# Score stage of an attention and ternary feed-forward kernel: one list of places, six banks in a ring, the mask on TensorE, fp32 weight loads

**Profile.** The page is one execution under the profiler, slowest core; times in us unless marked ns, Lnnn a source line. Parts: engine busy times, 40 slices in busy tenths (PEclk is TensorE's granted clock), DMA queues, the critical chain, the costliest instruction groups (busy, mean ns, idle before and its releaser), DMA issues.

```text
span 2830.9 us, 34627 instructions; the slowest of 8 cores (2822.0 to 2830.9 us)
## 1 busy us (share of the span) xinstructions
PE 2663.9 (94%) x12762; PEld 1231.1 (43%) x12762; DVE 1303.3 (46%) x2179; ACT 722.4 (26%) x1389; POOL 249.7 (9%) x211
## 2 busy tenths in 40 slices
PE   4989997778899989999999999999999999999999
PEld 2444443334344434444444444444444444444444
DVE  4466648477878953342433424324243242422423
ACT  0356652223334303112031120311203112021120
POOL 0001110000001500101001010010100101001000
PEclk9999999789999999999999999999999999999999
DMA  7255543224343101201012010120111201112000
GB/s 163 91 185 172 183 160 112 92 93 149 112 135 105 44 30 45 75 9 66 30 45 75 18 58 30 45 75 23 53 33 43 75 23 52 38 38 75 30 24 30
DMA packets 55044, 207.54 MB, mean 73 GB/s; under 512 B 6368, under 2 KB 7008, under 8 KB 51296
## 3 DMA queue, kind: packets, MB, share of 16 engines
q1 hardware_dynamic: 33264, 131.93, 13.5%
q0 software_dynamic: 21616, 73.41, 9.2%
HBM read 163.37 MB, written 48.23 MB: 75 GB/s over the span
## 4 chain that ended last, share of the span: by engine, by line
PE 85%; DVE 9%; issue 3%; DMA 1%; ACT 1%; DVEq 0%; SPq 0%; ACTq 0%
PE ps L807 29%; PE ps L793 27%; PE ps L695 12%; PE ps L781 8%; PE ps L682 7%; DVE bst L351 2%; DVE r L367 1%; DVE r L402 1%; PE ps L670 1%; DMA r<-x 1%; DMA r<-trilw 1%; PE ps L731 1%; DVE ps L399 1%; DVE xnt L520 0%; DVE w2s L523 0%
## 5 line engine op out<-in xcount | busy, mean ns | idle before, releaser
L807 PE MATMUL ps<-xnt,w1s 128*128 128x512 bf16 x4096 | 888.2, 379 | 5.9 <-ACT r L659 5.9
L659 ACT ACTIVATE r<-ps,b1l 128x512 f16<-128x512 f32 x512 | 351.8, 687 | 1476.4 <-PE ps L807 1476.4
L807 PEld LDWEIGHTS ps<-xnt,w1s 128*128 128x128 fp8e4 x4096 | 401.0, 98 | 490.4 <-issue 8.3
L695 PE MATMUL ps<-xnt,r 128*128 128x512 bf16 (+3 forms) x2304 | 475.3, 368 | 35.1 <-ACT ps L603 34.1
L550 DVE TENSOR_TENSOR r<-r,ps 128x512 f32<-128x512 f32 x384 | 263.9, 687 | 508.4 <-PE ps L793 491.2
L695 PEld LDWEIGHTS ps<-xnt,r 128*128 128x128 bf16 x2304 | 223.5, 100 | 278.7 <-issue 54.2
L559 DVE TENSOR_TENSOR xnt<-r 128x512 f16<-128x512 f16 x128 | 54.4, 425 | 596.0 <-ACT r L659 596.0
L341 POOL TENSOR_TENSOR r<-r 128x1024 f32<-128x1024 f32 x64 | 154.9, 2423 | 1617.0 <-DMA r<-x 1617.0
L402 DVE TENSOR_REDUCE r<-ps 128x1 f32<-128x512 f32 (+3 forms) x288 | 181.2, 644 | 204.9 <-PE ps L695 195.1
L603 ACT ACTIVATE ps<-ps,r 128x512 f32<-128x512 f32 (+3 forms) x288 | 179.8, 624 | 276.7 <-DVE r L402 275.0
L682 PE MATMUL ps<-xnt,r 128*128 128x512 bf16 x1024 | 231.4, 386 | 16.8 <-ACT r L615 16.8
(11 more groups left out here) (75 smaller groups left out, 1384.7 us busy)
## 6 DMA issues: line engine op xcount, KB each, us to landing
r<-x SPq DMA_DIRECT2D x128, 512.0 KB, 5.3
r<-w1t POOLq DMA_DIRECT2D x64, 512.0 KB, 4.2
r<-w2t POOLq DMA_DIRECT2D x64, 512.0 KB, 4.1
out<-r SPq DMA_DIRECT2D x64, 512.0 KB, 3.8
xs<-xnt SPq DMA_DIRECT2D x14, 1024.0 KB, 9.0
xnt<-xs SPq DMA_DIRECT2D x14, 1024.0 KB, 7.5
w1s<-wqt POOLq DMA_DIRECT2D x2, 1024.0 KB, 21.1
w1s<-wkt POOLq DMA_DIRECT2D x4, 512.0 KB, 31.9
```

Of the source, the lines that this page charges most:

```text
L659: a.activation(ht[:, f * 512:(f + 1) * 512], bank(4 + f % 2), AF.Gelu, bias=b1l[:, f:f + 1]).then_inc(a_h, 1)
L695: k = t.matmul(bank(m % 4, w), qt[:, o:o + 128], xnt[:, c * 4096 + j * 512:c * 4096 + j * 512 + w], start=j == 0, stop=j == NJ - 1)
L807: k = t.matmul(bank(4 + f % 2), w1s[:, j * FF + f * 128:j * FF + (f + 1) * 128], xnt[:, slot + j * 512:slot + (j + 1) * 512], start=j == 0 ...
```

**Timings so far.**

| | before |
|---|---|
| profiled execution | 2832.29 us |
| span of the slowest core | 2830.9 us |
| TensorE busy | 2663.9 us (94%) |
| VectorE busy | 1303.3 us (46%) |
| ScalarE busy | 722.4 us (26%) |
| GpSimd busy | 249.7 us (9%) |
| chain that ended last | TensorE 85%, VectorE 9%, issue 3% |
| HBM | 163.37 MB read, 48.23 MB written, 75 GB/s |

**Computes.**

```python
def _L0_attn_ref(X, Wq, bq, Wk, bk, Wv, bv):
    Q = X @ Wq + bq
    K = X @ Wk + bk
    V = X @ Wv + bv
    S_ = jnp.einsum('bqd,bkd->bqk', Q, K)
    S_ = jnp.tril(S_) / dk                      # dk = sqrt(1024)
    A = jax.nn.softmax(S_, axis=2)
    return jnp.einsum('bqk,bql->bql', A, V)     # row sum of A, times V

def _L0_ffn_ref(x, W1, b1, W2, b2):
    # _ternary(w): scale = mean(|w|); round(w / scale) clipped to -1, 0, 1
    h = jnp.einsum('bsd,fd->bsf', x, _ternary(W1)) + b1
    h = jax.nn.gelu(h, approximate=False)
    return jnp.einsum('bsf,df->bsd', h, _ternary(W2)) + b2

# x: (16, 4096, 1024) float32, W1: (4096, 1024), W2: (1024, 4096)
xn = _layernorm(x, axis=-1)
x = x + _L0_attn_ref(xn, ...) + _L0_ffn_ref(xn, ...)
```

**Modification.** One list, `takers`, gives every score tile and query tile a turn; the bank of each is the next of a ring of six (transposes keep banks 4 and 5). TensorE waits for the tile six turns back. The other engines walk the same list, and statistics, normalization, dot products, transposes, absolute sums and ternary tiles each have a place at one of its entries. ScalarE instead of VectorE copies the transposes out. The mask is a matmul of the identity with a triangle of -1e30, in the diagonal tiles' accumulation, in place of a VectorE instruction; the row term that it added goes into the final step. Wq and Wk are loaded as fp32 in 512 KB and 256 KB pieces on two hardware queues and cast by ScalarE and VectorE; A's first half is made over six banks as pieces land. x is loaded up to four groups ahead (8 tiles of room, 4 later on); |w| tiles have six buffers of their own. The thresholds are computed per weight. All five Strassen sums of W2 are VectorE's, and the second stage starts when 32 ternary tiles are done.

```diff
+RING = (6, 7, 0, 1, 2, 3)
...
+    wqf = xnt[:, 16384:32768].bitcast(F32)
+    wkf = [xnt[:, 8192:16384].bitcast(F32), w2s[:, 16384:32768].bitcast(F32)]
+    absb = w2s[:].bitcast(F32)
...
+    def terms(n):
+        return 4 * (n % G) + 4
+    def q_after(n):
+        if n == G - 1:
+            return [G, G + 1]
+        return [n + 2] if n != G - 2 and n + 2 < NG else []
+    takers = [("q", n, e) for n in range(2) for e in range(8)]
+    for n in range(NG):
+        takers += [("s", n, k) for k in range(terms(n))]
+        takers += [("q", m, e) for m in q_after(n) for e in range(8)]
+    turn = {t: i for i, t in enumerate(takers)}
+    def ring(kind, n, k):
+        return RING[turn[kind, n, k] % 6]
...
+    abs_at = {}
+    for first, last, base in ((0, 5, 0), (5, 8, 32)):
+        free = [t for t in takers if (t[0] == "s" and first <= t[1] < last and t[2] >= 4)
+                or (t[0] == "q" and first + 2 <= t[1] < min(last + 1, G) and t[2] % 2 == 1)]
+        for i, t in enumerate(some(free[:-3], 32)):
+            abs_at.setdefault(t, []).append(base + i)
+    tern_at = {}
+    free = [t for t in takers if t[0] == "s" and t[2] % 2 == 1 and
+            (t[1] in (5, 6) or t[1] == 7 and t[2] > 16 or 11 <= t[1] < 15 or t[1] == 15 and t[2] < 28)]
+    for i, t in enumerate(some(free, 64)):
+        tern_at.setdefault(t, []).append(i)
...
+    stats_at, norm_at = {}, {}
+    for m in range(2, NG):
+        for i in range(4):
+            if m == G + 1:
+                stats_at["s", G - 1, 4 + 2 * i] = 4 * m + i
+                norm_at["s", G - 1, 12 + i] = 4 * m + i
+            else:
+                stats_at["q", m - 1, i] = 4 * m + i
+                norm_at["q", m - 1, (4, 5, 6, 7)[i]] = 4 * m + i
+    trans_at, dot_at = {}, {}
+    for m in range(2, NG):
+        for i in range(4):
+            if m == G:
+                trans_at[G - 1, 4 + i] = 4 * m + i
+                dot_at[G - 2, 2 * i] = 4 * m + i
+            elif m == G + 1:
+                trans_at[G - 1, 18 + i] = 4 * m + i
+                dot_at[G - 1, 20 + 2 * i] = 4 * m + i
+            else:
+                trans_at[m - 2, i] = 4 * m + i
+                dot_at[m - 2, i if m % G == 2 else 2 * i] = 4 * m + i
+    A_REST = [(6, 0, 6), (7, 0, 7), (0, 1, 0), (1, 1, 1), (2, 1, 2), (3, 1, 3), (4, 1, 6), (5, 1, 7), (6, 1, 0), (7, 1, 1)]
...
-                if q >= 4:
-                    sp.wait_ge(v_dot, q - 3)
-                sp.dma_start(xld[:, i * 1024:(i + 1) * 1024], x_rows(q)).then_inc(d_x[i], 16)
+            for q in range(4 * n, 4 * n + 4):
+                if q >= 8:
+                    sp.wait_ge(v_xn, q - 8 + 1 if q < 28 else q - 4 + 1)
+                sp.dma_start(x_tile(q), x_rows(q)).then_inc(d_x[x_slot(q)], 16)
...
+            if n + 2 < G or G + 2 <= n + 2 < NG:
+                keep(n + 2)
...
+        def load_abs(k):
+            if k >= 6:
+                gp.wait_ge(a_abs, k - 5)
+            s = 2 + k % 6
+            gp.dma_start(absb[:, s * 1024:(s + 1) * 1024], w_src(k)).then_inc(d_abs[k % 6], 16)
...
+        def stats(q):
+            i = q % 4
+            v.wait_ge(d_x[x_slot(q)], 16 * x_use(q))
+            for h in range(2):
+                own.mark(v.bn_stats(bst[:, i * 12 + h * 6:i * 12 + h * 6 + 6], x_tile(q)[:, h * 512:(h + 1) * 512]))
+            if i == 3:
+                own.settle()
+                for i in range(4):
+                    own.mark(v.bn_aggr(mv[:, 2 * i:2 * i + 2], bst[:, i * 12:(i + 1) * 12]))
+                own.settle()
+                v.tensor_scalar(vpe[:], mv[:].rearrange("p (i k) -> p i k", k=2)[:, :, 1], 1e-5, None, ALU.add
+                                ).then_inc(v_var, 1)
+        def norm(q):
+            i = q % 4
+            v.wait_ge(a_rs, q // 4 + 1)
+            if q >= 4:
+                v.wait_ge(pe_t, q - 3)
+                v.wait_ge(v_dot, q - 3)
+            v.tensor_scalar(xnb[:, i * 1024:(i + 1) * 1024], x_tile(q), mv[:, 2 * i:2 * i + 1], rstd[:, i:i + 1],
+                            ALU.subtract, ALU.mult).then_inc(v_xn, 1)
+        def dot(q):
+            v.wait_ge(v_xn, q + 1)
+            v.wait_ge(v_dot, q)
+            v.scalar_tensor_tensor(junk, xnb[:, q % 4 * 1024:(q % 4 + 1) * 1024], 1.0, wbk, ALU.bypass, ALU.mult,
+                                   accum_out=dd[:, q:q + 1]).then_inc(v_dot, 1)
+        def term(n, k):
             g = n % G
-            if n >= G:
-                v.wait_ge(d_xs, 16 * (g + 1))
-            slot = xnt[:, g * 4096:(g + 1) * 4096].rearrange("p (j c) -> p j c", j=NJ)
-            for i in range(4):
-                q = 4 * n + i
-                v.wait_ge(pe_t, q + 1)
-                v.tensor_copy(slot[:, :, i * 128:(i + 1) * 128],
-                              bank16(4 + q % 2).rearrange("p (j c) -> p j c", j=NJ)).then_inc(v_xt, 1)
-        def term(n, m):
-            b, g = divmod(n, G)
-            c, qp = divmod(m - tb(n), 4)
-            tile = 4 * g + qp
+            c, qp = divmod(k, 4)
             w = 512 if c < g else (qp + 1) * 128
-            src = bank(m % 4, w)
+            col = (4 * g + qp) * NZ + (c if c < g else G)
+            m = tb(n) + k
             v.wait_ge(pe_s, m + 1)
-            col = tile * NZ + (c if c < g else G)
-            if c == g:
-                own.mark(v.scalar_tensor_tensor(src, src, dd[:, 4 * n + qp:4 * n + qp + 1], trilw[:, 512 - w:512],
-                                                ALU.add, ALU.mult))
-                own.settle()
-            v.reduce_max(nm[:, col:col + 1], src, axis=AX.X, negate=True).then_inc(v_mx, 1)
+            v.reduce_max(nm[:, col:col + 1], bank(ring("s", n, k), w), axis=AX.X, negate=True).then_inc(v_mx, 1)
...
+        def second_half(o):
+            v.wait_ge(d_wk[8 + o], 16)
+            v.tensor_copy(wk[:, o * 1024 + 512:(o + 1) * 1024],
+                          wkf[o // 4][:, (o % 4) * 1024 + 512:(o % 4) * 1024 + 1024]).then_inc(v_wk, 1)
...
+        for o in range(8):
+            v.wait_ge(d_wk[o], 16)
+            v.tensor_copy(wk[:, o * 1024:o * 1024 + 512], wkf[o // 4][:, (o % 4) * 1024:(o % 4) * 1024 + 512]
+                          ).then_inc(v_wk, 1)
+        for o in range(4):
+            second_half(o)
         v.wait_ge(pe_b, 2)
         for h in range(2):
-            own.mark(v.tensor_scalar(wbk[:, h * 512:(h + 1) * 512], bank(6 + h), INV, None, ALU.mult))
-        own.mark(v.tensor_scalar(kap[:], bank(5, 1), INV, None, ALU.mult))
-        own.settle()
-        v.tensor_copy(mrow[:, 0:1], kap[:]).then_inc(v_wbk, 1)
-        dots(0)
-        stats(1)
-        norm(1)
-        for h in range(2):
-            for dt in range(1, 8, 2):
-                v.wait_ge(pe_a, 8 * h + dt + 1)
-                v.tensor_scalar(aw[:, dt * 1024 + h * 512:dt * 1024 + (h + 1) * 512], bank(dt), INV, None, ALU.mult
-                                ).then_inc(v_a, 1)
-        evac_t(1)
-        dots(1)
+            v.tensor_scalar(wbk[:, h * 512:(h + 1) * 512], bank(6 + h), INV, None, ALU.mult).then_inc(v_wbk, 1)
+        v.wait_ge(pe_a, 6)
+        v.tensor_scalar(aw[:, 5 * 1024:5 * 1024 + 512], bank(5), INV, None, ALU.mult).then_inc(v_a, 1)
+        for o in range(4, 8):
+            second_half(o)
+        for q in range(4):
+            stats(q)
+        for q in range(4):
+            norm(q)
+        v.wait_ge(v_wbk, 2)
+        for q in range(4):
+            dot(q)
+        for q in range(4, 8):
...
+        for kind, n, k in takers:
+            if kind == "s":
+                if (n, k) == (G, 0):
+                    v.wait_ge(d_ini[0], 32)
+                term(n, k)
+                if (n, k) in dot_at:
+                    dot(dot_at[n, k])
+            elif n in (6, G):
+                if k == 0 and n == G:
+                    final(0)
+                if k == 1:
+                    weight_sum(0 if n == 6 else 1)
+                if k == 6:
+                    thresholds(0 if n == 6 else 1)
+            if (kind, n, k) in stats_at:
+                stats(stats_at[kind, n, k])
+            if (kind, n, k) in norm_at:
+                norm(norm_at[kind, n, k])
+            for i in tern_at.get((kind, n, k), []):
+                ternary(i)
...
+        for out, a, b, op in ((w2sum(1), w2q(1, 0), w2q(1, 1), ALU.add), (w2q(1, 0), w2q(1, 0), w2q(0, 0), ALU.subtract),
+                              (w2sum(2), w2q(0, 0), w2q(1, 1), ALU.add), (w2sum(0), w2q(0, 0), w2q(0, 1), ALU.add),
+                              (w2q(0, 1), w2q(0, 1), w2q(1, 1), ALU.subtract)):
+            for f in range(0, 16, 2):
+                fs = slice(f, f + 2)
+                k = v.tensor_tensor(out[:, fs, :], a[:, fs, :], b[:, fs, :], op, saturate=False)
+                if f < 14:
+                    own.mark(k)
+            k.then_inc(v_w2, 1)
...
+        def evac_t(q):
+            n, i = divmod(q, 4)
+            if n >= G:
+                a.wait_ge(d_xs, 16 * (n - G + 1))
+            elif n == 2:
+                a.wait_ge(v_wk, 16)
```

(178 more changed lines are left out.)

343 lines of the change are left out of this document (117 added, 226 removed).

**Estimate beforehand.** TensorE was taken to bound both stages, with gains only in the first: 15 us at the start, 75 of waits, 10 of clock, less 5 for the mask, net 95 less, 2737 us. Predicted 2735 us, between 2700 and 2782.

**Outcome.** The edit saved 4.9% of the run time.

The kernel after took 2688.19 us at the median; the ratio to the kernel before is 0.9511 (95% interval 0.9478 to 0.9543), so it is 4.9% faster. The forecast was 2735 us with a range from 2700 to 2782: the direction was right and the gain larger than forecast.

A forecast was written before the change was run, and what follows sets the result against it.

The forecast's parts named there:

- What bounds the kernel: Whole kernel: TensorE bounds both stages; nil gain in the second, about 165 us of waiting and lower clock in the first.
- The start, 15 us: Before the first query matmul: queries start near 65 us, perhaps 15 us earlier, still waiting for weights and x.
- Of the score stage's waits 25 us stay: First stage after the start: of 100 us of TensorE waits 25 stay, 75 saved; VectorE alternates ternary tiles and maxima.
- four separate queues of like weight: First-stage queueing waits: normalization 60.7 less 27.2 us, score banks 34.1, copied transposes 23.1, query banks 16.8; most removed by work ahead.
- The clock, 10 us: First stage: TensorE's granted clock rises as waits go and gives back about 10 us.
- each of the 512 transposes at 0.1 us: First stage: an estimate of 0.1 us per transpose, putting TensorE's own work at some 762 us.
- The mask's matmuls, 5 us: Diagonal score tiles: the mask costs TensorE 64 short matmuls, 5 us.
- The end, 10 us: First Strassen product: 40 W2 sums on VectorE last up to 70 us against 60 of other matmuls; about 10 us wait stays.

**Why the prediction was right in direction and too small in size.**

**What bounds the kernel: right.** The prediction said that TensorE bounds both stages, that the second one leaves nothing to gain, and that the first holds about 165 us of waiting and low clock. The second stage moved by 2.3 us (1903.7 to 1901.4), the first by 143.2 (927.2 to 784.0).

**The start, 15 us: right.** The first query matmul came at 64.3 us in place of 81.0. HBM and the queues delivered 268 GB/s over that stretch where the kernel before had 143. In every run with the new start the queries began at 61 to 66 us on all cores, in every run with the old one at 75 to 82 us; the parts of the new start were not run apart.

**Of the score stage's waits 25 us stay: this step failed.** Waits of 109.1 us in all fell to 6.3. (The prediction called them about 100 us; its own rows give 107.5: 33.5, 34.1, 23.1 and 16.8.) It reasoned that a quarter would stay because VectorE would still run through a ternary tile and a maximum in turn. It does, but each such item is 2 to 3 us, and nothing waited for it even with four banks, which hold four tiles of 1.73 us. What had hurt was one run in VectorE's list for each group: dot products and then statistics, 13 us with its own wait for x in the kernel before, between score tiles. ScalarE stood at the variances behind it, in 13 waits of 86.9 us in all before and in 4 of 3.9 us after; during the longest, 14.98 us, the four score banks filled up, and TensorE stood 8.49 us. In the new list the statistics and the normalization are still a run of about 8 us, but beside eight query tiles (13.8 us of TensorE), whose banks ScalarE alone empties. The prediction took the waits for rows, score banks, copied transposes and query banks as four separate queues of like weight, each to be thinned. VectorE's run was behind the first two: with its work moved out of the way in the old kernel, the waits for rows fell from 33.4 us to 2.1 and those for score banks from 34.1 to 12.8. The query banks' did not follow in that kernel: they grew from 16.8 us to 34.6.

**The main cause, shown.** With all else of the new kernel in place, and VectorE's statistics, normalization and dot products put back between the score tiles, the second stage began at 870.1 us in place of 784.0, and at 882.7 us when the transposes also came late: 86 to 99 us of the 126 by which the stage had shrunk, with VectorE's busy time all but unchanged (498.3 and 493.5 us beside 495.8). ScalarE's wait for the variances returned with them, 69.9 us in both; its place in ScalarE's list went back with VectorE's work, and no run parts the two. Transposes in bursts of four, with VectorE's list left new, cost 44 us. Both put back together cost 100 us, not 130: they overlap. The parts that the change's title puts first are small: four banks in turn in place of six cost nothing (2687.41 us beside 2686.95), the mask's move is worth about 6 us, and the copies' move to ScalarE 6 us.

**Yet the new places of the work do not carry it alone.** Put into the old kernel, with nothing else changed, they gave 46 us (876.6 in place of 922.3 at the median of the cores), and TensorE then waited 34.6 us for the two query banks. Six banks put into the old kernel alone moved the second stage to 895.0, about 30 us, as waits for rows and transposes grew by 12 us. More banks were worth something where bursts were left and nothing where they were gone, and the places need the loads or the banks that come with them; which of the two stays open.

**The clock, 10 us: too small.** The stage's time outside the listed waits fell from 737.1 us (846.2 less 109.1) to 713.4 (719.7 less 6.3), 23.7 us, although 64 mask matmuls came in. The granted clock went from 0.95 to 1.00: it is the waits that lowered it. With VectorE's work back between the score tiles, the same instructions and the waits again, it was 0.96; in the kernel before it was 0.78 where TensorE had been busy for 49.7 of 71 us. The Trainium skill, "TensorE: Matmul & The Clock Gate", section "HAM oscillation", says that pauses of the engine bring the half rate back and that it is paid beside the wait itself; the trace agrees in kind, with 23.7 us of pace beside 102.8 us of waits removed.

The prediction had left the clock little room. It put each of the 512 transposes at 0.1 us, an estimate without a row, and so TensorE's own work up to the second stage at 762 us; of the 165 us left, the waits took 141. The transposes cost about half of that. The kernel after, eight of them and what follows (start, duration):

```profile
404.67 0.61 PE L777 MATMUL ps<-ident_sb,r 128*128 128x128 bf16 x8
405.11 1.89 PE L810 MATMUL ps<-xnt,r 128*128 128x512 bf16 x8
```

Eight took 0.44 us; by estimate 512 take about 28 us, and TensorE's own work was about 737 us. By the same estimate the low clock had cost nearer 50 us than 24.

**The mask's matmuls, 5 us: about right.** Taking the 64 matmuls out and giving VectorE a pass instead made the kernel 6 us slower, so their cost is below what they save. In the trace each starts 0.05 to 0.06 us before the next matmul, by estimate 3.5 us in all.

**The end, 10 us: the size by luck.** The prediction let 40 W2 sums on VectorE last up to 70 us and the first Strassen product (the feed-forward's second half, which needs these sums) wait for them. They were done after 45.5 us, at 833.8 us. The first product started at 843.7 us without a wait; the second one waited, 13.3 us (9.7 in the kernel before), for VectorE's additions of the feed-forward's hidden values. The kernel after:

```profile
L905 PE MATMUL ps<-w2s,r x1024: 379/379/379, 843.7 to 2679.4; 128*128 128x512 fp8e4 x171
L905 PE MATMUL ps<-w2s,xnt x1024: 379/379/631, 860.6 to 2675.9; 128*128 128x512 fp8e4 x171
PE ps L905 <- DVE r L648: 13.3, 1, 13.3
```

These f16 additions stood behind 2.3 us of waiting for GpSimd and 8.4 us by which VectorE's instructions ran longer beside it, as told further below.

**The sum.** Forecast: 15 + 75 + 10 less 5. Measured: 16.7 at the start, 102.8 of waits, 23.7 of pace net of the mask, 2.3 at the end. Of the 50 us missed (2737 less 2687), 28 lie in the waits and 19 in the pace and the mask.

**What to carry to other kernels.**

Look for a run of work in an in-order engine that stands between items which another engine's buffers depend on, and compare its length with what those buffers hold; then move it to a stretch where that engine has no such items, before adding buffers. The engine that a wait names is often only the next in the chain: follow its own longest idle time one step back (here from TensorE to ScalarE's copy, to its wait for the variances, to VectorE's statistics). Size waits as a chain and not one by one: when one source feeds several of them, they leave together, and the clock comes back with them. Check it by putting the work back alone: here one queue of the four, for the query banks, needed something more.

**What the runs showed of the hardware that was not expected.**

VectorE's additions of two fp8 tiles took 3.02 to 3.37 us each while GpSimd made additions of its own (of W2 until 947.0 us, of b2 to x until 963.5 us), and 1.21 us once it had finished. The kernel before, from 927 us, where both work on the W2 sums:

```profile
938.09 1.21 DVE L520 TENSOR_TENSOR xnt<-w2s 128x1024 fp8e4<-128x1024 fp8e4 x1
939.23 3.02 DVE L521 TENSOR_TENSOR xnt<-w2s 128x1024 fp8e4<-128x1024 fp8e4 x1
...
961.22 3.37 DVE L520 TENSOR_TENSOR xnt<-w2s 128x1024 fp8e4<-128x1024 fp8e4 x1
964.50 1.21 DVE L521 TENSOR_TENSOR xnt<-w2s 128x1024 fp8e4<-128x1024 fp8e4 x1
```

In the kernel after all 40 sums are VectorE's, and they took 45.7 us where 32 had taken 54.8 beside GpSimd's eight. The contention did not go, it moved: GpSimd now waits for the sums and then adds b2 to the x tiles, and both engines pay for it in turn. GpSimd's first such addition started 0.3 us after VectorE's f16 additions, twenty of which ran at 0.42 us each, and took 8.70 us where the median is 2.35. Then GpSimd was ahead, and VectorE's next instruction and three f16 additions ran long (the first alone takes 1.27 us).

```profile
833.74 0.42 DVE L644 TENSOR_TENSOR xnt<-r 128x512 f16<-128x512 f16 x1
...
842.84 3.28 DVE L620 SCALAR_TENSOR_TENSOR r<-r,rr 128x1024 f32<-128x1024 f32 x1 [2.31 <-POOL r L441]
846.04 2.56 DVE L644 TENSOR_TENSOR xnt<-r 128x512 f16<-128x512 f16 x1
...
834.04 8.70 POOL L441 TENSOR_TENSOR r<-r 128x1024 f32<-128x1024 f32 x1 [55.47 <-DVE w2s L605]
```

The Trainium skill, "SBUF — State Buffer", section "Who interferes with whom", says that a `tensor_tensor` of VectorE with both inputs in SBUF contends with GpSimd's reads, and that the order of issue decides which of the two blocks. The trace agrees: the one that began second ran long, 8.70 us beside 2.35 on GpSimd and 2.56 us beside 0.42 for the same instruction on VectorE.

The casting loads of the kernel before landed late: 21.1 us in the median for a 1 MB piece of Wq and 31.9 us for a 512 KB piece of Wk. As fp32 over the hardware queues a 512 KB piece of Wq landed in 16.9 us, with ScalarE's cast (eight in 7.7 us) on top, while the 256 KB pieces of Wk took 21.1 and 24.9 us; the stretch as a whole moved 268 GB/s in place of 143. These times run from issue to landing and include queueing behind other pieces, so the gain of fp32 loads over casting ones is not shown by them alone.
